# Two linked layers on eight cores: the output gates' bias added after the matmul instead of inside it, loads regrouped, and a new order of all stages

## The chip, the cores and the metric

The kernel runs on all 8 cores of one Trainium2 chip. Each core works alone on 4 of the 32 sequences, with its own copy of the weights; nothing is exchanged. The metric is the device time in microseconds of the slowest core. Engines are named as in the profile: PE is TensorE, PEld its weight loads, DVE VectorE, ACT ScalarE, POOL GpSimd, SP SyncE, which here only starts transfers.

## The reference

Cut to what matters, for `x` of 32 sequences x 256 tokens x 128 features:

```
x = x + layernorm(mlstm(layernorm(x)))
x = x + layernorm(ffn(layernorm(x)))

mlstm:  q, k/8, v = x@Wq.T, x@Wk.T, x@Wv.T         8 heads of 64
        i = exp(x@Wi.T + bi); f = exp(x@Wf.T + bf)   one gate a head and token
        o = sigmoid(x@Wo.T + bo)                    512 output gates a token
        C = f*C + i*v k^T; n = f*n + i*k            scan over the tokens
        h = (C q) / max(|n q|, 1) * o
        return layernorm(h) @ W_out.T

ffn, 2 layers: shift half the features by a token; q, k, v = h@wqkv; q and k
        normalised and rotated; attention in windows of 64; + o@wo;
        then shift, layernorm, a*gelu(g), @w2, + residual
```

The kernel has the recurrence in closed form: scores k·q times exp of differences of cumulated gates, masked to the lower triangle. All data are float32. The sigmoid is taken as tanh of half the argument, plus one, times one half.

## The kernel before

The features of a sequence are 2 tiles of 128 tokens. The `mlstm` stage and the two `ffn` layers are cut into named pieces: `x_stats`, `x_norm`, `x_turn` (statistics, normalisation and transpose of the input), `heads_k`, `heads_q`, `heads_v`, `heads_o` (projections), `gates`, `gate_bias` and `decays0/1` (gates for all four sequences at once, then exponentials), `weights0/1/2`, `heads_out0..3`, `outputs0/1`, `mlstm_project`, and in each layer `query`, `key`, `value`, `scores`, `probs`, `values`, `residual` and the three `mlp_up` and `mlp_down`.

The order is written out by hand: the table `SLOTS` gives each piece, for each of the four sequences, a number on each engine, and `walk` goes through them in rising order on each engine separately. A digit string `BANKS` says which of the 8 PSUM banks each use takes. Within an engine nothing passes anything else; across engines semaphores hold the order. So one waiting instruction holds all behind it on its engine.

In the first microseconds SP and ACT start the loads, each on its own queue. SP: `x_in` of sequences 0 and 2, `mw[:, 1]` (the key weights), `mw[:, 2]` (values), the bias rows, then the output weights, rotary tables and the layers' weights. ACT: `x_in` of 1, `cols` (small weights, among them those of the gates), `x_in` of 3, `mw[:, 0]` (queries), `mw[:, 3]` (output gates). DVE takes statistics of `x_in` (L1128), POOL makes the inverse deviation (L869, L870), DVE normalises (L1134, written to `th`), PE transposes (L472), ACT copies to `nT` (L962), and PE makes the keys (L509).

The bias `bo` of the output gates is added in PSUM. It is loaded as 128 x 4 numbers, DVE splits it into three bfloat16 parts (L1157 to L1160), three small transfers of SP place the parts as the first three rows of `bias3`, which POOL had set to zero (L822), and for each of the 8 gate tiles a second matmul multiplies `ones_bf` by `bias3` (L524) behind the projection (L521). ACT then takes the tanh out of each bank (L986).

Of the kernel before, what the change touches and what calls it, by code (L numbers as in the profile page):

```python
# [40 lines left out]
BIAS_ROWS = 128  # L41
# [20 lines left out]
        "picks": (None, None, None, (  0,), None),  # L62
        "split_biases": (None, None, (  9,), None, (  0,)),
        "masks": (None, None, None, (  5,), None),
        "fold_biases": (( 15,), None, ( 13,), None, None),
        "scale_weights": (None, None, None, (  6,), None),
# [3 lines left out]
        "x_turn": ((  2,   0,   4,   3), (  1,   0,   3,   2), None, None, None),  # L70
        "x_stats": (None, None, (  4,   0,   2,   1), (  3,   1,   4,   2), None),
        "heads_k": (( 10,   1,  41,   7), None, ( 12,  11,  33,  10), None, None),
        "x_norm": (None, None, (  6,   3,   7,   5), None, None),
        "heads_q": (( 11,   6,  48,  37), (  8,   4,  26,  20), None, None, None),
        "gates": ((  5,), None, (  8,), None, None),
        "gate_bias": ((  8,), (  5,), None, None, None),
        "decays0": (( 13,   9,  43,  30), (  9,   6,  23,  15), None, (  9,   7,  24,  17), None),
        "decays1": (( 17,  12,  55,  36), ( 10,   7,  36,  17), None, ( 11,  10,  29,  18), None),
        "heads_o": (( 19,  14,  67,  45), ( 13,  11,  40,  24), None, None, None),
        "heads_v": (( 23,  21,  71,  52), ( 14,  12,  44,  28), None, None, None),  # L80
# [9 lines left out]
        "head_stats": (None, None, ( 29,  28,  70,  61), ( 20,  15,  41,  36), None),  # L90
        "divide0": (None, None, None, ( 13,  12,  37,  30), None),
        "mlstm_project": (( 46,  40,  91,  83), None, ( 35,  30,  77,  66), ( 22,  19,  44,  39), None),
        "mlstm_residual": (None, None, ( 36,  32,  80,  71), ( 23,  21,  45,  42), None),
        "mlstm_out": (None, None, ( 39,  34,  82,  74), None, None),
        "divide1": (None, None, None, ( 16,  14,  38,  33), None),
    },
    1: {
        "value0": (( 63,  61, 111,  96), ( 35,  33,  82,  64), None, None, (  3,   2,   9,   1)),
# [167 lines left out]
def block_kernel(nc, x, mlstm_w, small, bias_rows, w_out_in, wqkv, wo, w1, w2, rotary, out):  # L266
    ctx = ExitStack()
    with ctx:
        def sb(name, shape, dt=F32):
# [166 lines left out]
        with nc.Block() as block:  # L436
# [1001 lines left out]
```

## Time and profile before

| | |
|---|---|
| time, median of 3 runs | 262.15 us (262.12 to 262.54) |
| time of the profiled execution | 261.97 us |
| its span, slowest core (core 4) | 259.9 us |
| spans of the 8 cores | 257.7 to 259.9 us |
| busy: PE, DVE, ACT, POOL | 240.3, 180.1, 179.4, 149.5 us |
| HBM read | 5.57 MB |

The span is from the first to the last instruction of a core, and the time has 2.1 us around it. A busy time counts an instruction from its start to its end, so that of PE holds also waits too short to show between pipelined matmuls.

### The profile page before, as it was taken

The page shows a single profiled execution, that of the slowest core. Times are in us where ns is not written, and L with a number is a line of the kernel's source. Part 1 is how long each engine was busy: PE and PEld are TensorE (multiplying, and loading weights), DVE is VectorE, ACT ScalarE, POOL GpSimd, SP SyncE. Part 2 cuts the span into 40 slices and gives each one's busy share as a digit, 9 for nine tenths or more (in the row PEclk, how much of TensorE's full clock was granted, in tenths as well). Part 3 has the DMA queues.
Part 4 walks back from the last instruction along what each step waited for, and adds up shares of the span by engine and source line. Part 5 has one row for each costly group of instructions (what it writes and reads, how often), then busy time and mean ns, then how long its engine had stood idle before and what let it go on. Part 6 is the DMA issues. An engine that isn't in the chain of part 4 may idle for free.

```text
span 259.9 us, 6288 instructions; the slowest of 8 cores (257.7 to 259.9 us)
## 1 busy us (share of the span) xinstructions
PE 240.3 (92%) x2442; PEld 179.8 (69%) x2442; DVE 180.1 (69%) x400; ACT 179.4 (69%) x558; POOL 149.5 (58%) x160
## 2 busy tenths in 40 slices
PE   0299999999999999999998999999999999999991
PEld 0178745997565588855796776678775597898881
DVE  2419145867798978998896456987565987544685
ACT  1016865460968947998678998588998698897440
POOL 4350650365436998859978323998621998743222
PEclk9999999999999999999999999999999999999999
DMA  6992000000000000013011000030200001300011
GB/s 110 350 318 79 1 3 3 5 0 0 3 0 3 0 4 3 4 31 70 11 24 30 4 0 3 0 74 9 45 0 3 0 3 29 76 4 10 13 40 40
DMA packets 7733, 9.11 MB, mean 35 GB/s; under 512 B 3736, under 2 KB 5400, under 8 KB 7576
## 3 DMA queue, kind: packets, MB, share of 16 engines
q1 hardware_dynamic: 6984, 7.79, 11.4%
q10 hardware_dynamic: 720, 0.93, 1.0%
q8 instruction: 19, 0.31, 0.5%
q14 instruction: 10, 0.08, 0.1%
HBM read 5.57 MB, written 0.52 MB: 23 GB/s over the span
## 4 chain that ended last, share of the span: by engine, by line
PE 77%; ACT 14%; DVE 4%; DMA 3%; issue 1%; ACTq 0%; POOLq 0%; POOL 0%; DVEq 0%
PE bank L614 14%; PE bank L604 8%; ACT work L1048 7%; PE bank L509 6%; PE bank L521 6%; PE bank L624 4%; PE bank L646 4%; PE bank L656 4%; PE bank L576 3%; PE bank L550 3%; DMA x_in<-x 3%; PE bank L668 3%; PE bank L690 3%; PE bank L679 2%; PE bank L680 2%; ACT L1073 2%
## 5 line engine op out<-in xcount | busy, mean ns | idle before, releaser
L906 POOL TENSOR_TENSOR rotr<-prod 128x1024 f32<-128x1024 f32 x16 | 37.9, 2367 | 22.5 <-DVE prod L1251 21.3
L1048 ACT ACTIVATE work<-bank,nbias 128x128 f32<-128x128 f32 x128 | 45.6, 387 | 4.6 <-DVE nbias L1266 4.6
L614 PE MATMUL bank<-wqkv_sb,work 128*128 128x512 f32 x96 | 46.3, 607 | 0.5 <-ACT work L1017 0.4
L1251 DVE TENSOR_TENSOR prod<-bank,rot 128x1024 f32<-128x1024 f32 x32 | 38.5, 1213 | 8.2 <-ACT sqr L1025 7.4
L922 POOL TENSOR_TENSOR work<-work,rden 128x1024 f32<-128x1024 f32 x16 | 30.3, 1897 | 15.6 <-DVE rden L1278 15.6
L916 POOL TENSOR_TENSOR rotr<-rotr,rs 128x1024 f32<-128x1024 f32 x16 | 30.4, 1902 | 6.1 <-ACT rs L1032 5.1
L1048 ACT ACTIVATION_READ_ACCUMULATOR work<-bank,nbias 128x1 f32 x128 | 29.1, 228 | 0.0
L1266 DVE TENSOR_REDUCE nbias<-bank 128x4 f32<-128x512 f32 x32 | 21.3, 680 | 9.3 <-PE bank L646 9.2
L614 PEld LDWEIGHTS bank<-wqkv_sb,work 128*128 128x128 f32 x96 | 16.5, 189 | 15.1 <-issue 13.2
L1025 ACT ACTIVATE sqr<-bank 128x512 f32<-128x512 f32 x32 | 19.0, 605 | 6.3 <-PE bank L614 6.1
L869 POOL TENSOR_SCALAR veps<-stats 128x2 f32<-128x2 f32 x24 | 4.6, 193 | 31.2 <-DVE stats L1128 30.9
L1003 ACT ACTIVATE work<-bank,src_bias 128x256 f32<-128x256 f32 x32 | 15.9, 497 | 6.4 <-PE bank L534 6.4
L1257 DVE TENSOR_REDUCE ss<-sqr 128x16 f32<-128x1024 f32 x16 | 19.4, 1210 | 0.2
L870 POOL TENSOR_TENSOR rstd<-veps,minus_half 128x2 f32<-128x2 f32 x24 | 16.7, 697 | 2.0
L509 PE MATMUL bank<-nT,mw 128*128 128x256 f32 x64 | 16.8, 415 | 0.5 <-ACT nT L962 0.5
L624 PEld LDWEIGHTS bank<-ident,rotr 128*128 128x128 f32 x128 | 14.4, 141 | 4.0 <-issue 3.7
L656 PE MATMUL bank<-ident,work 128*128 128x128 f32 x128 | 16.8, 274 | 0.1
L646 PE MATMUL bank<-kT,qT 64*64 64x128 f32 (+1 forms) x512 | 16.8, 258 | 0.0
L624 PE MATMUL bank<-ident,rotr 128*128 128x128 f32 x128 | 16.8, 275 | 0.0
L887 POOL TENSOR_SCALAR_AFFINE_SELECT work<-work 128x512 f32<-128x512 f32 x16 | 9.7, 636 | 12.2 <-ACT work L1004 12.1
L656 PEld LDWEIGHTS bank<-ident,work 128*128 128x128 f32 x128 | 14.4, 141 | 3.0 <-issue 2.2
L472 PE MATMUL bank<-ident,th 128*128 128x128 f32 x24 | 5.3, 327 | 12.0 <-DVE th L1134 12.0
(139 smaller groups left out, 578.2 us busy)
## 6 DMA issues: line engine op xcount, KB each, us to landing
work<-v SPq DMA_DIRECT2D x16, 128.0 KB, 2.3
wqkv_sb<-wqkv_in SPq DMA_DIRECT2D x1, 1536.0 KB, 11.0
w_sb<-w_in SPq DMA_DIRECT2D x1, 684.0 KB, 13.2
mw<-mlstm_w_in SPq DMA_DIRECT2D x2, 256.0 KB, 8.2
mw<-mlstm_w_in ACTq DMA_DIRECT2D x2, 256.0 KB, 8.9
wo_sb<-wo_in SPq DMA_DIRECT2D x1, 512.0 KB, 12.2
out<-stream SPq DMA_DIRECT2D x8, 64.0 KB, 1.6
stream<-stream SPq DMA_DIRECT2D x8, 56.0 KB, 2.1
```

The lines of the kernel that those rows point to most:

```text
L509: last = T.matmul(use.tile[:, e * SEQ:(e + 1) * SEQ], w[:, p2 * P:(p2 + 1) * P], nT[b][:, :], start=True, stop=True)
L604: last = T.matmul(use.tile[:, t * C:(t + 1) * C], hT[b, l][:, k, t * P:(t + 1) * P], w[:, k, :], start=(k == 0), stop=(k == 3))
L614: T.matmul(use.tile[:, :], sT[b][:, t * P:(t + 1) * P], wqkv_sb[:, l - 1, w * HD:(w + 1) * HD], start=True, stop=True))
L624: last = T.transpose(use.tile[:, k * P:(k + 1) * P], flat[:, k * P:(k + 1) * P], ident[:, :])
L646: last = T.matmul(outs[i][a:a + WINDOW, j, 0:n], q[:, t * P + a:t * P + a + WINDOW], k[:, at:at + n], start=False, stop=j == 3)
L656: last = T.transpose(use.tile[:, j * P:(j + 1) * P], probs[b][k][:, h, :], ident[:, :])
L906: g.tensor_tensor(rotr[j][:, :, :, :].rearrange("p w h (u e) -> p (w h) u e", u=2), first, second, ALU.add)\
L916: g.tensor_tensor(r, r, by, ALU.mult).then_inc(rot_ready[b].sem, 1)
L922: g.tensor_tensor(part, part, rsum[b][:, t, :].unsqueeze(2).broadcast_to([P, H, P]), ALU.mult)\
L1048: ins = A.activation(probs[b][t][:, h, :], use.tile[:, j * P:(j + 1) * P], ACT.Exp, bias=nbias[b][:, t, h:h + 1], accum_out=rsum[b][:, t, ...
L1251: V.tensor_tensor(prod[j][:, :, w, :, :], src, tab, ALU.mult).then_inc(use.free, 1)
L1266: V.tensor_reduce(nbias[b][:, t, i:H:2], wait_full(use)[:, :].rearrange("p (h t) -> p h t", h=4), axis=AXX, op=ALU.max, negate=True).then_ ...
```

## The change

The bias comes as one row of 512 numbers, and one transfer on SP spreads it over all 128 partitions (`gate_bias`, 128 x 512 float32). The splitting on DVE, the three small transfers, the memsets of `bias3` and `ones_bf` and the 8 matmuls of L524 are gone. A new piece on DVE, `gate_sums`, reads each gate bank, adds `gate_bias` and writes `th`; it frees the bank. ACT takes the tanh of both tiles in one instruction of 1024 columns, `th` to `th`, and signals `gate_ready`, for which `head_outputs` waits.

The loads are regrouped: SP starts `x_in` of sequence 0, then `mw` in the order 1 (keys), 0 (queries), 2 (values), then the bias; ACT starts `x_in` of 1, 2 and 3, then `cols`, then `mw[:, 3]`. All numbers of `SLOTS` and all of `BANKS` are new.

```diff
-        "split_biases": (None, None, (  9,), None, (  0,)),
-        "x_turn": ((  2,   0,   4,   3), (  1,   0,   3,   2), None, None, None),
-        "x_stats": (None, None, (  4,   0,   2,   1), (  3,   1,   4,   2), None),
-        "heads_o": (( 19,  14,  67,  45), ( 13,  11,  40,  24), None, None, None),
+        "x_turn": ((  3,   0,   2,   5), (  2,   0,   1,   3), None, None, None),
+        "x_stats": (None, None, (  3,   0,   2,   5), (  3,   0,   2,   4), None),
+        "heads_o": (( 18,  19,  52,  41), ( 12,  13,  33,  20), ( 14,  15,  40,  31), None, None),
...
                 def mlstm_token_heads(b, l, w, gate):
...
-                        last = T.matmul(use.tile[:, :], nT[b][:, t * P:(t + 1) * P], w, start=True, stop=not gate)
-                        if gate:
-
-                            last = T.matmul(use.tile[:, :], ones_bf[:, :], bias3[:, 0:HD], start=False, stop=True)
...
-                for b in (0, 2):
-                    sp.dma_start(x_in[b][:, :, :], xv[b]).then_inc(x_loaded[b].sem, 16)
-                for j in (1, 2):
+                sp.dma_start(x_in[0][:, :, :], xv[0]).then_inc(x_loaded[0].sem, 16)
+                for j in (1, 0, 2):
                     sp.dma_start(mw[:, j, :], mlstm_w[:, j, :]).then_inc(mw_loaded[j], 16)
-                sp.dma_start(bias_n[:, :], bias_rows).then_inc(bias_loaded, 16)
+                sp.dma_start(gate_bias[:, :], bias_row.broadcast_to([P, HD])).then_inc(bias_loaded, 16)
...
-                    for t, use in enumerate(made[b, l, "o"]):
-                        A.activation(th[b][:, t, :], wait_full(use)[:, :], ACT.Tanh, scale=0.5).then_inc(use.free, 1)
+                    for use in made[b, l, "o"]:
+                        act.wait_ge(use.free, use.value)
+                    A.activation(th[b][:, :, :], th[b][:, :, :], ACT.Tanh, scale=0.5).then_inc(gate_ready[b].sem, 1)
...
-                act.dma_start(x_in[1][:, :, :], xv[1]).then_inc(x_loaded[1].sem, 16)
+                for b in (1, 2, 3):
+                    act.dma_start(x_in[b][:, :, :], xv[b]).then_inc(x_loaded[b].sem, 16)
                 act.dma_start(cols[:, :], small).then_inc(gates_loaded, 16)
-                act.dma_start(x_in[3][:, :, :], xv[3]).then_inc(x_loaded[3].sem, 16)
-                for j in (0, 3):
-                    act.dma_start(mw[:, j, :], mlstm_w[:, j, :]).then_inc(mw_loaded[j], 16)
+                act.dma_start(mw[:, 3, :], mlstm_w[:, 3, :]).then_inc(mw_loaded[3], 16)
...
+                def gate_sums(b, l):
+                    once.wait(bias_loaded, 16)
+                    for t, use in enumerate(made[b, l, "o"]):
+                        V.tensor_tensor(th[b][:, t, :], wait_full(use)[:, :], gate_bias[:, :], ALU.add).then_inc(use.free, 1)
...
                 def head_outputs(b, l, t, g2):
...
+                    once.wait(gate_ready[b].sem, 1)
```

Three places show the new order. The names carry the sequence or bank as a digit. First DVE, from the first statistics on, before:

```order
L1128 BN_STATS stats1<-x_in1 128x6
L1128 BN_STATS stats3<-x_in3 128x6
L1128 BN_STATS stats2<-x_in2 128x6
L1134 TENSOR_SCALAR th1<-x_in1,stats1,rstd1 128x128 x2
L1128 BN_STATS stats0<-x_in0 128x6
L1134 TENSOR_SCALAR th3<-x_in3,stats3,rstd3 128x128 x2
```

and in the changed kernel:

```order
L1104 BN_STATS stats1<-x_in1 128x6
L1110 TENSOR_SCALAR th1<-x_in1,stats1,rstd1 128x128 x2
L1104 BN_STATS stats2<-x_in2 128x6
L1104 BN_STATS stats0<-x_in0 128x6
L1110 TENSOR_SCALAR th2<-x_in2,stats2,rstd2 128x128 x2
L1104 BN_STATS stats3<-x_in3 128x6
L1110 TENSOR_SCALAR th0<-x_in0,stats0,rstd0 128x128 x2
```

The normalisation of sequence 1 stood behind the statistics of 3 and 2 and now follows its own statistics directly.

Second PE, its first instructions (`nT1` is the transposed sequence 1; the first `mw` rows are keys), before:

```order
L472 MATMUL bank0<-ident,th1 128x128 x2
L509 MATMUL bank1<-nT1,mw 128x256 x2
L509 MATMUL bank2<-nT1,mw 128x256 x2
L472 MATMUL bank3<-ident,th0 128x128 x2
L472 MATMUL bank4<-ident,th3 128x128 x2
L472 MATMUL bank5<-ident,th2 128x128 x2
L491 MATMUL bank6<-nT0,cols 64x256
```

and in the changed kernel, where the second `mw` rows are queries:

```order
L463 MATMUL bank0<-ident,th1 128x128 x2
L500 MATMUL bank1<-nT1,mw 128x256 x2
L500 MATMUL bank2<-nT1,mw 128x256 x2
L463 MATMUL bank3<-ident,th2 128x128 x2
L463 MATMUL bank4<-ident,th0 128x128 x2
L500 MATMUL bank5<-nT1,mw 128x256 x2
L500 MATMUL bank6<-nT1,mw 128x256 x2
L463 MATMUL bank7<-ident,th3 128x128 x2
L482 MATMUL bank0<-nT0,cols 64x256
```

The first two pieces are the same; then the queries of sequence 1 moved ahead of the transpose of 3 and of the gates.

Third ACT, where the last output gates are taken (the tanh rows are those that write `th`), before:

```order
L1025 ACTIVATE sqr<-bank 128x512
L1030 ACTIVATE rs<-rs 128x16
L1032 ACTIVATE rs<-rs 128x16
L1025 ACTIVATE sqr<-bank 128x512
L1073 ACT_TABLE_LOAD
L986 ACTIVATE th<-bank 128x512 x2
L1025 ACTIVATE sqr<-bank 128x512
L1073 ACT_TABLE_LOAD
L1030 ACTIVATE rs<-rs 128x16
```

and in the changed kernel:

```order
L1002 ACTIVATE sqr<-bank 128x512 x2
L951 ACTIVATE qT<-bank 128x512 x2
L963 ACTIVATE th<-th 128x1024
L1049 ACT_TABLE_LOAD
L1007 ACTIVATE rs<-rs 128x16
L1009 ACTIVATE rs<-rs 128x16
```

The last tanh stood between two pieces that take logarithms and needed a table load on either side; now it stands ahead of the first of them. ACT has 9 table loads before and 7 in the changed kernel.

## Rows read from the trace of the kernel before

**Rows 1.** Spans and granted clock of three of the eight cores

```profile
core 4: 259.9 us, clock 0.999
core 5: 257.7 us, clock 0.998
...
core 7: 259.8 us, clock 0.997
```

**Rows 2.** Stretches, core 4: length; busy PE, PEld, DVE, ACT, POOL; PEclk; DMA; GB/s

```profile
12.00:15.70 3.70, 3.54 (x8) 2.75 (x9) 1.21 (x4) 0.10 (x1) 2.99 (x11) 1.00 1.02 370
...
30.00:110.00 80.00, 80.00 (x894) 57.14 (x896) 61.80 (x162) 53.82 (x147) 46.73 (x61) 1.00 0.01 2
110.00:190.00 80.00, 77.90 (x829) 57.60 (x822) 59.91 (x97) 67.41 (x236) 55.41 (x38) 1.00 0.11 25
190.00:260.00 70.00, 63.93 (x652) 51.48 (x650) 46.62 (x97) 48.56 (x153) 34.78 (x30) 1.00 0.08 20
...
80.00:90.00 10.00, 10.00 (x65) 5.33 (x64) 9.45 (x20) 9.62 (x23) 7.97 (x7) 1.00 0.01 2
```

**Rows 3.** Pieces of the chain that ended last: start us, us, what

```profile
1.72 7.88 DMA x_in<-x
...
52.80 1.73 PE bank L509 x8
...
140.10 2.90 ACT work L1048 x16
...
155.30 1.99 PE bank L614 x4
...
251.69 2.83 PE bank L690 x24
```

**Rows 4.** Timeline of the start: start us, us, engine line op [idle before]

```profile
3.89 0.43 DVE L1128 BATCH_NORM_STATS2 stats<-x_in 128x6 f32<-128x256 f32 x1 [2.10 <-DMA x_in<-x]
...
4.69 0.71 POOL L870 TENSOR_TENSOR rstd<-veps,minus_half 128x2 f32<-128x2 f32 x1
...
9.62 0.76 DVE L1128 BATCH_NORM_STATS2 stats<-x_in 128x6 f32<-128x256 f32 x2 [5.29 <-DMA x_in<-x]
...
10.29 0.58 DVE L1134 TENSOR_SCALAR th<-x_in,stats,rstd 128x128 f32<-128x128 f32 x2
...
12.16 3.78 PE L509 MATMUL bank<-nT,mw 128*128 128x256 f32 x8 [0.47 <-ACT nT L962]
...
17.11 1.94 PE L491 MATMUL bank<-nT,cols 128*64 128x256 f32 x8
```

**Rows 5.** `mw` on core 4: SP's two issues (first and last start), all four landings

```profile
L758 SPq DMA_DIRECT2D mw<-mlstm_w_in x2: 432/432/432, 1.7 to 2.2; - x2
...
DMA to landing us min/median/max: 7.7/8.7/9.0
```

**Rows 6.** Transfers: tile, queue, count, KB each, median us from issue to landing

```profile
x_in<-x SPq DMA_DIRECT2D x2, 128.0 KB, 3.5
...
cols<-small_in ACTq DMA_DIRECT2D x1, 141.0 KB, 4.3
```

**Rows 7.** PE's first instructions on core 5, then on core 7

```profile
8.94 0.66 PE L472 MATMUL bank<-ident,th 128*128 128x128 f32 x2 [8.94 <-DVE th L1134]
...
11.33 0.66 PE L472 MATMUL bank<-ident,th 128*128 128x128 f32 x2 [11.33 <-DVE th L1134]
```

**Rows 8.** PE timeline from a bias matmul to the next instruction: start us, us

```profile
28.51 0.38 PE L524 MATMUL bank<-bias,ones_bf 128*128 128x512 bf16 x1
28.73 1.02 PE L521 MATMUL bank<-mw,nT 128*128 128x512 f32 x2
```

**Rows 9.** Groups by line and form: busy us, mean ns | idle before

```profile
L1191 DVE TENSOR_TENSOR work<-bank,work 128x512 f32<-128x512 f32 x16 | 10.2, 682 | 6.8 <-PE bank L550 6.5 <-POOL work L887 0.4
...
L986 ACT ACTIVATE th<-bank 128x512 f32<-128x512 f32 x8 | 4.4, 622 | 0.0
...
L1073 ACT ACT_TABLE_LOAD x8 | 10.3, 1283 | 0.1
```

More of the change, by code:

```diff
@@ L40 @@
 NORM_SCALE = 256.0
-BIAS_ROWS = 128
 TABLES = {
@@ new lines @@
+        "x_stats": (None, None, (  3,   0,   2,   5), (  3,   0,   2,   4), None),
+        "heads_k": ((  9,   1,   7,  11), None, ( 12,   7,  10,  11), None, None),
+        "x_norm": (None, None, (  6,   1,   4,   8), None, None),
+        "heads_q": (( 15,   4,  50,  12), (  8,   5,  32,  11), None, None, None),
+        "gate_bias": ((  8,), (  4,), None, None, None),
+        "gates": ((  6,), None, (  9,), None, None),
+        "decays0": (( 14,  10,  39,  25), (  7,   6,  23,  15), None, (  9,   6,  26,  12), None),
@@ new lines @@
+        "decays1": (( 17,  13,  49,  26), ( 10,   9,  24,  17), None, ( 11,  10,  27,  13), None),
+        "heads_o": (( 18,  19,  52,  41), ( 12,  13,  33,  20), ( 14,  15,  40,  31), None, None),
+        "heads_v": (( 24,  27,  68,  47), ( 14,  16,  38,  26), None, None, None),
[9 rows of a table added]
+        "head_stats": (None, None, ( 33,  30,  70,  53), ( 19,  17,  40,  30), None),
+        "mlstm_project": (( 48,  45,  89,  71), None, ( 37,  34,  74,  57), ( 22,  20,  42,  33), None),
+        "divide0": (None, None, None, ( 15,  14,  36,  25), None),
@@ L263, in __init__, with block_kernel @@
         self.full, self.full_at = None, 0
-def block_kernel(nc, x, mlstm_w, small, bias_rows, w_out_in, wqkv, wo, w1, w2, rotary, out):
+def block_kernel(nc, x, mlstm_w, small, bias_row, w_out_in, wqkv, wo, w1, w2, rotary, out):
     ctx = ExitStack()
@@ L398, in block_kernel @@
         nrm_ready = counts("normalised_ready")
+        gate_ready = counts("output_gates_ready")
         hn_ready = counts("head_outputs_ready")
@@ L515, in mlstm_token_heads @@
                     once.wait(mw_loaded[2 + gate], 16)
-                    if gate:
-                        once.wait(bias3_ready, 16 * SPLIT)
-                        once.wait(zeros_ready, 1)
                     for t in range(NT):
                         use = claim((b, l, "o" if gate else "v"))
-                        last = T.matmul(use.tile[:, :], nT[b][:, t * P:(t + 1) * P], w, start=True, stop=not gate)
-                        if gate:
-                            last = T.matmul(use.tile[:, :], ones_bf[:, :], bias3[:, 0:HD], start=False, stop=True)
-                        full(use, to_act, last)
+                        last = T.matmul(use.tile[:, :], nT[b][:, t * P:(t + 1) * P], w, start=True, stop=True)
+                        full(use, to_dve if gate else to_act, last)
                 def spread_gates(b, l, pairs):
@@ L568, in mlstm_values @@
                     once.wait(zeros_ready, 1)
-                    wait_evacuated(made[b, l, "v"] + made[b, l, "o"] + made[b, l, f"weights{g2}"])
+                    wait_evacuated(made[b, l, "v"] + made[b, l, f"weights{g2}"])
                     if t == 1:
@@ L765, in _ @@
                 sp.dma_start(w2_sb[:, :, :, :], w2).then_inc(layer_loaded, 16)
-                def place_biases(b, l):
-                    sp.wait_ge(parts_ready, 1)
-                    sp.wait_ge(rows_zeroed, 1)
-                    for part in range(SPLIT):
-                        sp.dma_start(bias3[part:part + 1, :], bias_parts[:, part, :]).then_inc(bias3_ready, 16)
                 def move_rows(b):
@@ L1152, in zeros_and_ones @@
                     ins.then_inc(zeros_ready, 1)
-                def split_biases(b, l):
-                    dve.wait_ge(bias_loaded, 16)
-                    hi, mid, lo = (bias_parts[:, part, :] for part in range(SPLIT))
-                    link(V.tensor_copy(hi, bias_n[:, :]))
-                    link(V.tensor_tensor(bias_rest[:, :], bias_n[:, :], hi, ALU.subtract))
-                    link(V.tensor_copy(mid, bias_rest[:, :]))
-                    V.tensor_tensor(lo, bias_rest[:, :], mid, ALU.subtract).then_inc(parts_ready, 1)
                 def fold_biases(b, l):
@@ L1318, in _ @@
                     "heads_k": mlstm_k,
+                    "heads_o": gate_sums,
                     "weights0": lambda b, l: weigh0(b, l, 0),
```

91 lines of the change are left out of this document (39 added, 52 removed), and 120 rows, old and new, of the table SLOTS.

## The prediction

> **What bounds the kernel now.** I read the stretches first. From 30 to 110 us PE is busy 80.00 of 80 us; from 110 to 190 it is 77.90, and from 190 to the end, which is at 259.9, 63.93 [rows 2]. The last matmuls end at 251.69 + 2.83 = 254.5 us [rows 3]; the 5.4 us after them are the final residual, normalisation and store. So PE stands idle 2.1 us in 110 to 190, and 259.9 - 190 - 63.93 - 5.4 = 0.6 us from 190 to its last matmul. The other engines are below it everywhere but in places: at 80 to 90 us DVE has 9.45 and ACT 9.62 of 10 us [rows 2], and the chain goes through ACT from 140.10 to 155.30 us while PE has other work [rows 3]. What holds the end is PE's work from its start to 254.5 us.
>
> Then the start. The chain's first long piece is the load of `x_in`, 7.88 us from 1.72 on, so to 9.6 us [rows 3]. The timeline tells which one. DVE has the statistics of sequence 1 already at 3.89 us and POOL its inverse deviation at 4.69 + 0.71 = 5.40, but DVE's next instruction is the statistics of sequence 3, whose load is the third on ACT's queue; DVE waits 5.29 us until 9.62, does two, and normalises sequence 1 only at 10.29. The first keys are made on PE at 12.16 [rows 4]. PE loses some 5 us here to a load that its first piece doesn't need.
>
> Does an earlier start reach the end? The cores of this one execution answer it. PE starts at 8.94 us on core 5 and at 11.33 on core 7, 2.39 apart [rows 7]; their spans are 257.7 and 259.8, 2.1 apart [rows 1]. Behind the start the program has nearly a fixed length, 248.8 and 248.5 us. Nine tenths of that shift or more are seen at the end; what is missing of a tenth, 0.4 us on the gain below, is less than my bounds, and I leave it out.
>
> **The start, before and after.** In the new order DVE normalises sequence 1 directly after its statistics. From the normalisation's start (10.29) to the first keys (12.16) it is 1.87 us [rows 4]. With the deviation ready at 5.40, PE could make keys at 5.4 + 1.87 = 7.3 us. That is one bound: a gain of 12.16 - 7.3 = 4.9 us, if the key weights have landed. They are the second condition. They were third on SP's queue, issued at 1.70, and the shortest of the four `mw` transfers took 7.7 us to land [rows 5]; I take it for the keys: 9.4 us. If the new place brings nothing, keys start at 9.4 and the gain is 12.16 - 9.4 = 2.8 us. That is the other bound. Now they are second on SP's queue, with 128 KB less ahead, and issued when the second transfers were, about 0.5 us sooner. Transfers in that second place landed fast: `cols` of 141 KB 4.3 us after issue, and the two `x_in` of SP 3.5 us in the median [rows 6]; so from 1.2 us on, at 5.5 and near 5. The keys have 256 KB, twice that. Between 5.5 and 9.4 I take 8.3 us, nearer to the late end, since what was issued at 1.7 on either queue landed at 9.4 to 9.6 whatever its size. Gain 12.16 - 8.3 = 3.9 us.
>
> If the landing went by the bytes ahead on the queue, 384 KB with its own in place of 512, the keys would land after three quarters of the time, near 7 us, and the gain would be the full 4.9: 255.5 us in the end. The landings at 9.4 to 9.6 us of 128 and 256 KB alike fit it badly, and I give it 0.15. It is the rule of the Trainium skill, page DMA: Bandwidth & Descriptors, section Queues, rings and completion order, which has the queues of SP and ACT on the same 16 DMA engines, served in turn, each in its own ring's order.
>
> What is late next. The transposes of 2 and 0, behind the keys, need loads that are second on ACT's queue and first on SP's; the normalisation of 0 stands behind the statistics of 3, so at 9.6 + 0.4 or so, while PE gets there at 8.3 + 3.8 = 12.1. The queries' weights, third on SP, should land between 9.4 and 11 us and are wanted behind these transposes, past 12.5. `cols` is now fourth on ACT, behind 384 KB; and the query weights, which stood there before, took at most 9.0 us from issue [rows 5] and so landed at 11 to 12, and the gates are wanted at 8.3 + (17.11 - 12.16) + 1.7 = 15 us. So no further load binds. The bias spread over 128 partitions writes 256 KB where 2 KB were loaded, and is wanted on DVE near 25 us; it also delays the output weights, tables and layers' weights by the time of one `mw` transfer, at 370 GB/s [rows 2] 0.7 us, and none of those is wanted before 25 us. If that cover were gone, 0.7 us would be the price.
>
> **The matmuls.** Eight bias matmuls of 512 columns go. A record of 0.38 us overlaps the next one; the start to start time is 28.73 - 28.51 = 0.22 us [rows 8], and 8 of them are 1.7 us. All eight lie in stretches where PE is fully busy, so the whole of it counts.
>
> **DVE and ACT.** DVE gets eight additions of 128x512 from PSUM. The nearest row is the decay product of the same size, 682 ns [rows 9]: 8 x 0.68 = 5.5 us, less 0.7 us for the splitting. From 30 to 110 us DVE has 61.80 of 80 [rows 2], and half of the additions come ahead of 30 us. A bank is freed after 0.7 us, while PE takes 0.86 for the next projection. I cost it at nothing; without cover, it would be 4.8 us. ACT's eight tanh of 622 ns become four of 1024 columns, each at most twice as long, so between 0 and some 2 us less; three small transfers and their wait on SP go, which held nothing. The two table loads that go are 2 x 1.28 = 2.6 us of ACT [rows 9], next to the place where ACT has 9.62 of 10 us, but PE is fully busy there. I take 0, and 2.6 as a bound for a gain.
>
> **The new order behind the start.** Almost every piece stands elsewhere. What PE can win by a perfect order is its visible idle, 2.1 + 0.6 us, and the waits that the pipelined records hide. What it can lose has no row. I take 0, and 2.5 us to either side, about the visible idle.
>
> **The sum.** 261.97 us for the profiled execution - 3.9 - 1.7 = 256.4 us. The median of the runs is 0.2 us above that execution, which changes nothing here: 256.5 us. The measurement can tell 0.2%, or 0.5 us, from no change.
>
> **The rivals.**
>
> *The clock takes part back.* The first keys take 3.78 us for 8 records, 1.73 for 8 of the same later [rows 3, 4]: PE does its first work at half pace, as at 1.2 GHz rather than 2.4, though the granted clock is printed as 1.00 [rows 2]. PE had stood idle up to then. If an early start only means that PE works in pieces, waiting for keys and then for queries, more work falls into that phase: the eight records of the queries cost 2.0 us more and the transposes, at the same ratio, some 0.5. Then 256.5 + 2.5 = 259.0. For it: PE would do its first transposes at 6.2 us and wait 1.5 us or so for keys. Against: from the keys on nothing is missing. The Trainium skill, page TensorE: Matmul & The Clock Gate, section on the HAM clock gate, has the half rate as the resting state, released by sustained work and restored by idleness; the trace's 3.78 against 1.73 agrees.
>
> *The order also helps.* If the 2.6 us of table loads are felt and the hidden waits shrink, and the keys land early: 256.5 - 3 = 253.5. For it: ACT is on the chain for 15 us at 140. Against: PE is at work all through.
>
> *The start is not felt.* The shift is eaten by a later stall, such as a late `cols`. Then only the matmuls count, less a little: 261 to 262, within the measurement of no change at worst. Against it stand the eight cores.
>
> *Slower.* The stretch of 140.10 to 155.30 us, where the chain is ACT's alone, costs PE little now, since another sequence's matmuls fill it. If the new order leaves such a stretch without filling, PE stands for its 15.2 us less what little can be put there. From 5.6 us on, just over a third of the stretch, it eats all the gain; half of it gives 256.5 + 7.6 = 264.1 us. For it: the numbers of all pieces are new and the additions put DVE in front of the tanh, whose result `head_outputs` waits for. Against: the sequences keep their lead over each other, 0 and 1 ahead, 3, then 2.
>
> **How the numbers follow.** My forecast 0.66, of which 0.15 for the keys by bytes, with its own range 254.8 to 258.2 (3.9 by its bounds 2.8 and 4.9, and the order by a little less than its 2.5 us). Clock or a late load 0.11, order helps 0.12, start not felt 0.04, slower 0.07. The range of eight in ten reaches to both neighbours: 253.4 to 259.4 us. Faster by over 0.2%: the first three and half of the fourth, 0.90; within 0.2% 0.03; slower 0.07.
>
> **What would show it.** Right: PE's first keys between 7.3 and 9.4 us on the slowest core, with the wait for the load of `mw` instead of that of `x_in`; no L524; DVE busy near 185 us, ACT near 176; PE fully busy from 30 to 110 us again, and from its first keys to the end of its last matmul 242.4 - 1.7 = 240.7 us. It would be wrong if the keys land after 9.5 us, if PE's first full pace comes more than 7 us after its first keys, or if PE's idle from 110 us on grows beyond 5 us.

## The result, and the profile after

The changed kernel takes 0.9671 of the time of the kernel before, 95% interval 0.9623 to 0.9719. On the 262.15 us of before that is 253.5 us, 8.6 less, with the interval 252.3 to 254.8. The profiled execution took 254.44 us, against 261.97 before. It was the slowest of four: the others took 254.22, 252.98 and 252.90 us. All times of runs below are their ratio times 262.15 us; executions in which the cores of one die ran at a lower clock are left out, among them six of the eight with the matmuls put back. The expectations name times as they were measured, beside a kernel before of about 262.6 us.

First the spans after; the slowest core is core 0, 7.2 us below the slowest before [rows 1].

```profile
core 0: 252.7 us, clock 0.991
core 1: 250.5 us, clock 0.995
...
core 7: 249.9 us, clock 0.992
```

The stretches of core 0, columns as in [rows 2], and the whole span under them.

```profile
30.00:110.00 80.00, 79.89 (x899) 56.55 (x898) 70.00 (x177) 55.12 (x155) 49.29 (x66) 1.00 0.04 9
110.00:190.00 80.00, 79.48 (x843) 61.76 (x842) 56.60 (x100) 71.67 (x245) 55.22 (x34) 1.00 0.08 18
190.00:254.00 64.00, 54.84 (x605) 45.24 (x603) 40.97 (x87) 40.07 (x131) 33.37 (x29) 0.95 0.09 22
0.00:254.00 254.00, 236.03 (x2434) 180.45 (x2434) 180.04 (x403) 176.04 (x552) 149.04 (x159) 0.99 0.14 37
```

PE is still the busy engine. From 110 to 190 us it stands 0.5 us instead of 2.1. The clock of 0.95 in the third row is that of the end: up to PE's last matmul, at 246.2 us, it is 1.00. DVE has 8 us more work in 30 to 110 us than before and carries it. Then the start, on the same core.

```profile
3.60 0.43 DVE L1104 BATCH_NORM_STATS2 stats<-x_in 128x6 f32<-128x256 f32 x1 [1.95 <-DMA x_in<-x]
...
5.22 0.60 DVE L1110 TENSOR_SCALAR th<-x_in,stats,rstd 128x128 f32<-128x128 f32 x2 [1.19 <-POOL rstd L846]
...
7.10 3.78 PE L500 MATMUL bank<-nT,mw 128*128 128x256 f32 x8 [0.47 <-ACT nT L938]
...
12.06 0.43 DVE L1104 BATCH_NORM_STATS2 stats<-x_in 128x6 f32<-128x256 f32 x1 [2.78 <-DMA x_in<-x]
...
13.05 0.69 PE L463 MATMUL bank<-ident,th 128*128 128x128 f32 x2 [1.74 <-DVE th L1110]
...
13.53 3.15 PE L500 MATMUL bank<-nT,mw 128*128 128x256 f32 x8
...
16.82 1.94 PE L482 MATMUL bank<-nT,cols 128*64 128x256 f32 x8
```

The first keys begin at 7.10 us, 5.1 sooner than in [rows 4]. But the input of sequence 3 landed only for 12.06, its statistics stand ahead of the normalisation of 0, and PE waited 1.74 us for that. The gates begin at 16.82 instead of 17.11 us. They now have the queries of sequence 1 ahead of them, 1.7 us of work at full pace, so the start brings 0.3 + 1.7 = 2.0 us on the slowest cores. The queries took 3.15 us here, because six of the eight matmuls were slow again after the wait, 0.58 to 0.64 us a record instead of 0.38:

```profile
L500 PE MATMUL bank<-nT,mw x6: 581/634/635, 13.5 to 15.7; 128*128 128x256 f32 x6
```

On core 1 the keys themselves were late, as the wait of PE for `mw` shows.

```profile
6.49 0.66 PE L463 MATMUL bank<-ident,th 128*128 128x128 f32 x2 [6.49 <-DVE th L1110]
8.85 3.75 PE L500 MATMUL bank<-nT,mw 128*128 128x256 f32 x8 [1.70 <-DMA mw<-mlstm_w_in]
...
15.02 1.94 PE L482 MATMUL bank<-nT,cols 128*64 128x256 f32 x8
```

**A yardstick.** Each core's span less the start of its gates is what the program takes behind its start, its body. Before it is 259.9 - 17.11 = 242.8 us on core 4, and 242.8 to 243.2 on all eight, although their gates begin at 14.8 to 17.1. After it is 252.7 - 16.82 = 235.9 on core 0, and 235.3 to 236.1 on all; with the 1.7 us of queries, which moved out of it, 237.0 to 237.8. So one profiled run gives eight readings within 0.8 us, clear of the start. In the other kernels they spread over 0.4 to 1.5 us, and over 1.9 to 2.7 us in four of them, for reasons given below (a late bias, or the clock). The table has the medians, with the 1.7 us added where the new order is used.

| kernel | ratio [interval] | time | gates begin | body |
|---|---|---|---|---|
| before | 1 | 262.15 | 14.8 to 17.1 | 242.8 |
| before, bias matmuls left out | 0.9959 [0.9944, 0.9974] | 261.1 | 14.4 to 17.8 | 241.9 |
| before, two table loads fewer | 0.9999 [0.999, 1.0008] | 262.1 | 14.1 to 17.8 | 242.8 |
| before, new start on DVE | 0.993 [0.9913, 0.9947] | 260.3 | 11.8 to 15.3 | 243.6 |
| the same, and new queues | 0.9978 [0.9968, 0.9988] | 261.6 | 13.4 to 15.4 | 244.3 |
| new bias code, old order | 1.0143 [1.0125, 1.0162] | 265.9 | 14.6 to 17.9 | 247.0 |
| the same, one tanh later | 1.0057 [1.004, 1.0075] | 263.6 | 14.6 to 17.7 | 244.7 |
| after | 0.9671 [0.9623, 0.9719] | 253.5 | 14.5 to 16.8 | 237.4 |
| after, 8 matmuls put back | 0.9733 [0.9714, 0.9752] | 255.2 | 14.2 to 16.9 | 238.4 |
| after, one table load more | 0.9704 [0.9686, 0.9722] | 254.4 | 14.3 to 16.2 | 238.7 |
| after, two table loads more | 0.982 [0.9796, 0.9843] | 257.4 | 14.7 to 16.6 | 240.5 |
| after, old queues | 0.9702 [0.9689, 0.9714] | 254.3 | 14.2 to 16.1 | 237.4 |
| after, statistics of 3 later | 0.9653 [0.964, 0.9665] | 253.1 | 13.9 to 16.5 | 237.4 |
| the same, input of 3 on SP | 0.9666 [0.9649, 0.9682] | 253.4 | 13.5 to 15.2 | 237.6 |

The body fell by 5.5 us before rounding. PE's transposes of the layers' inputs show where: L483 on core 4 before, then L474 on core 0 after (duration in ns, then first and last start in us).

```profile
L483 PE MATMUL bank<-ident,stream x16: 272/273/332, 62.8 to 195.6; 128*128 128x128 f32 x16
...
L483 PE MATMUL bank<-ident,stream x16: 272/273/330, 64.7 to 197.3; 128*128 128x128 f32 x16
```

```profile
L474 PE MATMUL bank<-ident,stream x16: 272/273/330, 64.4 to 191.8; 128*128 128x128 f32 x16
```

(The first of the rows before is core 0's.) From the gates to the first of the sixteen it is 47.6 us on core 4 before and on core 0 after. From the first to the last, 132.6 to 132.8 us pass on either core of before, and 127.4 after. From there to the end of the last matmul it is 57.2 and 54.4 us. What follows the last matmul grew, from 5.4 to 6.5 us. From the gates to its last matmul PE stands visibly idle 2.7 us before and 1.9 after; the rest of what it gained lies where its records are closed.

### The profile page after: what moved, and what is told of

Same layout as the page of the kernel before. It is cut to its first block, busy times and chain, and to the rows that moved or that the text cites. A ratio compares the mean times of both kernels' runs of the same rounds, so it can differ in the third digit from the quotient of the medians.

```text
span 252.7 us, 6275 instructions; the slowest of 8 cores (249.9 to 252.7 us)
## 1 busy us (share of the span) xinstructions
PE 236.0 (93%) x2434; PEld 180.5 (71%) x2434; DVE 180.0 (71%) x403; ACT 176.0 (70%) x552; POOL 149.0 (59%) x159
## 4 chain that ended last, share of the span: by engine, by line
PE 67%; ACT 18%; DVE 6%; DMA 6%; issue 1%; SPq 1%; POOL 0%; ACTq 0%; DVEq 0%
PE bank L599 12%; ACT work L1025 8%; PE bank L589 6%; PE bank L509 6%; PE bank L500 5%; PE bank L641 4%; DMA x_in<-x 4%; PE bank L561 3%; PE bank L675 3%; PE bank L535 3%; PE bank L664 3%; PE bank L665 3%; PE bank L631 2%; PE bank L653 2%; PE bank L609 2%; DVE prod L1224 2%
## 5 line engine op out<-in xcount | busy, mean ns | idle before, releaser
L599 PE MATMUL bank<-wqkv_sb,work 128*128 128x512 f32 x96 | 46.9, 604 | 0.1
L1224 DVE TENSOR_TENSOR prod<-bank,rot 128x1024 f32<-128x1024 f32 x32 | 37.9, 1211 | 1.7 <-ACT sqr L1002 1.6
L599 PEld LDWEIGHTS bank<-wqkv_sb,work 128*128 128x128 f32 x96 | 16.2, 190 | 12.3 <-issue 10.9
L980 ACT ACTIVATE work<-bank,src_bias 128x256 f32<-128x256 f32 x32 | 16.9, 531 | 3.3 <-PE bank L519 3.3
L500 PE MATMUL bank<-nT,mw 128*128 128x256 f32 x64 | 18.3, 440 | 0.5 <-ACT nT L938 0.5
L609 PEld LDWEIGHTS bank<-ident,rotr 128*128 128x128 f32 x128 | 14.4, 141 | 4.3 <-issue 3.2
L641 PEld LDWEIGHTS bank<-ident,work 128*128 128x128 f32 x128 | 14.5, 140 | 4.2 <-issue 2.5
L631 PE MATMUL bank<-kT,qT 64*64 64x128 f32 (+1 forms) x512 | 16.8, 258 | 0.0
L609 PE MATMUL bank<-ident,rotr 128*128 128x128 f32 x128 | 16.8, 274 | 0.0
L1266 DVE SCALAR_TENSOR_TENSOR work<-bank,cols,th 128x256 f32<-128x256 f32 (+1 forms) x24 | 10.8, 475 | 7.8 <-ACT th L1038 7.6
```

The lines of the kernel that those rows point to most:

```text
L500: last = T.matmul(use.tile[:, e * SEQ:(e + 1) * SEQ], w[:, p2 * P:(p2 + 1) * P], nT[b][:, :], start=True, stop=True)
L599: T.matmul(use.tile[:, :], sT[b][:, t * P:(t + 1) * P], wqkv_sb[:, l - 1, w * HD:(w + 1) * HD], start=True, stop=True))
L609: last = T.transpose(use.tile[:, k * P:(k + 1) * P], flat[:, k * P:(k + 1) * P], ident[:, :])
L631: last = T.matmul(outs[i][a:a + WINDOW, j, 0:n], q[:, t * P + a:t * P + a + WINDOW], k[:, at:at + n], start=False, stop=j == 3)
L641: last = T.transpose(use.tile[:, j * P:(j + 1) * P], probs[b][k][:, h, :], ident[:, :])
L1224: V.tensor_tensor(prod[j][:, :, w, :, :], src, tab, ALU.mult).then_inc(use.free, 1)
```

## The experiments

### The price of the matmuls

The 8 matmuls put back into the changed kernel, with zeros:

```diff
+                        if gate:
+                            last = T.matmul(use.tile[:, :], ones_bf[:, :], zero_bf[:, :], start=False, stop=True)
```

> The changed kernel, with the eight extra matmuls of 512 bfloat16 columns put back behind the gate projections, now multiplying ones by zeros, so nothing of the result changes; loads, order and the vector additions stay. Theory A (PE bounds every stretch they stand in, each costs its start-to-start time): +1.7 us against the changed kernel's 253.6, so 255.3. Rival B (part of what the new order brought is that these matmuls also delayed the evacuation of the gate banks): +3 us or more, 256.6. Rival C (they hide in waits of PE that the trace counts as busy): +0.5 us or less.

And left out of the kernel before (L524 gone, `stop=True` at L521):

> The kernel before with its 8 bias matmuls simply left out, so that the bias of the output gates is missing; the splitting, the transfers, the order and the loads stay. It prices the matmuls apart from everything that took their place: the old order with the new bias code came out at 266.7 us, and at 264.2 us with one tanh later. Theory A: the matmuls cost what they occupy, 1.7 us: 260.6 us, a ratio of 0.991 to 0.995; then the additions on DVE and what waits for them cost 6 us and 3.5 us in those two kernels. Theory B: the matmuls filled time in which PE would have waited for ACT to free banks, and leaving them out brings under 0.5 us: 262 us or more, ratio 0.998 or above; then the old order was bound by more than PE, and the additions cost only 4 and 2 us.

The body grew by 1.0 us in the first and fell by 0.9 in the second; the times moved by 1.6 and 1.1 us, the first with an interval of over 1 us to either side. By its time the first fits Theory A; the second lies between its theories. The body decides: about 1.0 us, 0.13 for a matmul that occupies PE for 0.22 [rows 8]. Some 0.7 of the 1.7 us filled time in which PE would have waited.

### The new code in the old order

The changed kernel with the table of numbers, the banks and the queues of before; the additions are given places of their own on DVE:

```diff
-        "heads_o": (( 18,  19,  52,  41), ( 12,  13,  33,  20), ( 14,  15,  40,  31), None, None),
+        "heads_o": (( 19,  14,  67,  45), ( 13,  11,  40,  24), (15.5, 12.5, 53.5, 34.5), None, None),
```

> The bias code of the changed kernel (spread by its load, added by DVE, tanh in place) under the order and the banks of the kernel before, with the loads in their old order; the new additions on DVE stand at the places that PE's gate projections have. Theory A (the eight matmuls give their 1.7 us in any order and DVE's additions are hidden): 262.6 - 1.7 = 260.9. Rival B (in the old order DVE's additions delay it where it is 93% busy, at 70 to 90 us, and take the 1.7 us back): 262 to 264. Rival C (fewer instructions also free hidden waits): under 260.

It is 3.7 us slower than before, above all three theories, and 5.1 us in the body above the old kernel without its matmuls. Its timeline on core 1, by engine:

```profile
87.59 1.28 DVE L1159 TENSOR_TENSOR th<-bank,gate_bias 128x512 f32<-128x512 f32 x2
...
88.32 1.98 PE L509 MATMUL bank<-mw,nT 128*128 128x512 f32 x4 [1.14 <-DVE th L1159]
...
88.96 1.06 ACT L964 ACTIVATE th<-th 128x1024 f32<-128x1024 f32 x1 [3.55 <-DVE th L1159]
...
90.52 1.28 ACT L1051 ACT_TABLE_LOAD   x1
...
93.35 0.37 PE L623 MATMUL bank<-first_band,ident_bf 64*64 64x512 bf16 x1 [1.96 <-ACT kT L1019]
```

DVE had been at work almost without a break (one of 0.41 us in the 17 us before) and reached the additions at 87.59 us. ACT waited 3.55 us for the tanh, with a table load, logarithms and copies behind it, and PE then waited 1.96 us for one of these copies. In 80 to 110 us PE had 26.90 of 30 us. The next run moves that tanh alone:

```diff
-        "heads_o": (( 19,  14,  67,  45), ( 13,  11,  40,  24), (15.5, 12.5, 53.5, 34.5), None, None),
+        "heads_o": (( 19,  14,  67,  45), ( 13,  11,  44.5,  24), (15.5, 12.5, 53.5, 34.5), None, None),
```

> The old order with the new bias code, as in the run that came out at 266.7 us, with one number changed: ACT's tanh of sequence 2 stands 9 pieces' worth later (40 to 44.5). Theory A: the loss of 3.8 us against the kernel before comes largely from this one place. DVE's two additions of sequence 2 come at 87.6 us, 5 us behind the place where ACT wants their result, and ACT waited 3.5 us with all that stands behind the tanh; PE then lost 3.1 us in 80 to 110 us. With the tanh later, 263 to 265 us, a ratio to the kernel before of 1.000 to 1.008, and no wait of ACT for th above 1 us in 80 to 110 us. Theory B: the loss is DVE's 5.3 us of additions themselves, or the sum of many small shifts; then 266 to 267 us (1.013 or more) as before, although the wait is gone.

2.3 us came back (263.6 against 265.9), the same in the body, and no wait of ACT for `th` is left there. Theory A holds: 2.3 of the 3.7 us lost against the kernel before were one place. Part of that is the clock: behind the waits, 90 to 100 us had a granted clock of 0.83 on cores 0, 1, 4 and 6, with bodies of 247.5 to 247.9 us, and of 1.00 on the other four, with 245.9 to 246.5; with the tanh moved it is 1.00 on all eight. Still 2.8 us of body remain above the old kernel without its matmuls; they are what the new code cost in an order that was not made for it.

### Table loads

Two loads put ahead of the logarithms near 90 us of the changed kernel, then one:

```diff
+                    if (b, l, t) == (1, 1, 1):
+                        A.preload_act_table_set("exp_and_others")
+                        A.preload_act_table_set(tables[-1])
```

> The changed kernel with two table loads of ScalarE put back, one after the other, ahead of the logarithms of sequence 1's second tile in the first ffn layer, near 90 us, so ACT has 9 again. Theory A (PE is fully busy there, ACT's loads are hidden): within 0.5 us of 253.6. Rival B (ACT is late for PE there although PE shows no idle time): up to 2 x 1.28 = 2.6 us more, 256.2, which would be most of the gain that my sum lacks.

> The changed kernel with a single load of the table that is already in place, put ahead of the logarithms near 90 us, where two loads cost about 4 us. Theory A: ACT is the engine that PE waits for at this place and each load is felt with its 1.28 us and what it sets late: about 2 us, so 255.3 to 256 us, a ratio to the kernel before of 0.973 to 0.977. Theory B: the first 1.3 us are absorbed by the slack that PE's queue has there and only the second load was felt: 253.6 to 254.3 us, ratio 0.967 to 0.970.

And the other way round, the kernel before with two loads fewer:

```diff
-                        A.activation(th[b][:, t, :], wait_full(use)[:, :], ACT.Tanh, scale=0.5)
+                        A.activation(th[b][:, t, :], wait_full(use)[:, :], ACT.Exp if b == 2 else ACT.Tanh, scale=0.5)
```

> The kernel before, with the exponential in place of the tanh for the output gates of sequence 2 alone (part of the computation is changed); the table in place has it, so the two table loads around it are gone and ACT has 7, as in the changed kernel. Theory A (PE is fully busy at 84 to 89 us, the loads are hidden): within 0.5 us of 262.6. Rival B (they are felt, as the loads put back into the changed kernel cost 4 us): 1.3 to 2.6 us less, 260 to 261.3, and most of the gain that my sum lacks is explained.

In the old order two loads fewer are worth nothing, as its Theory A has it. In the new one the first load adds 1.3 us to the body, which is the load itself; the time grew by 0.9 us, at the upper end of Theory B, but the body says that the load is felt, as in Theory A. Two loads cost more than Rival B's 2.6 us. On core 4 with two:

```profile
90.11 1.28 ACT L1007 ACT_TABLE_LOAD   x1
...
91.40 1.28 ACT L1008 ACT_TABLE_LOAD   x1
...
92.70 0.21 ACT L1010 ACTIVATE rs<-rs 128x16 f32<-128x16 f32 x1
...
94.23 0.37 PE L623 MATMUL bank<-first_band,ident_bf 64*64 64x512 bf16 x1 [2.47 <-ACT kT L1021]
94.24 0.40 PE L623 MATMUL bank<-band,ident_bf 64*64 64x512 bf16 x1
```

PE waits 2.47 us, nearly the 2.59 from the first load to the logarithm, so there is next to no slack left at this place. The Trainium skill, page ScalarE: Activation LUTs, section What ACT_TABLE_LOAD costs, adds a drain to the load and comes to about 2.7 us a switch, by which two would be an estimated 5.3; the trace agrees with its 1283 ns for the load, but the whole of two is 2.59 us here.

The eight cores split over what follows the wait. 90 to 100 us on core 4 and on core 1:

```profile
90.00:100.00 10.00, 7.53 (x129) 6.12 (x127) 5.86 (x18) 5.27 (x13) 4.73 (x5) 0.83 0.12 26
```

```profile
90.00:100.00 10.00, 7.52 (x136) 5.62 (x134) 7.48 (x22) 6.86 (x23) 7.22 (x7) 1.00 0.10 22
```

The wait is the same, 7.5 of 10 us busy. On cores 0, 4 and 7 the granted clock then stood at the lower of its two levels for a time (0.83 in the mean), and their bodies are 239.7 to 240.1 us; on the other five it stayed at 1.00, with 237.6 to 239.1 (both without the 1.7 us added in the table). So a wait of 2.5 us costs PE some 1.5 us more when the clock falls behind it, and the slowest core sets the time. Together they come to the 3.9 us that two loads cost. The rule is on the page TensorE: Matmul & The Clock Gate of the Trainium skill, section on the HAM clock gate: idleness takes the clock to its half level. The trace agrees on three cores and not on five.

### The start

The kernel before with the new order of DVE and POOL in the start alone, then with the new queues too:

```diff
-        "x_stats": (None, None, (  4,   0,   2,   1), (  3,   1,   4,   2), None),
+        "x_stats": (None, None, (  2,   0,   4.5,   4), (  2,   1,   4,   3), None),
-        "x_norm": (None, None, (  6,   3,   7,   5), None, None),
+        "x_norm": (None, None, (  3,   1,   7,   5), None, None),
```

> The kernel before with one edit: on DVE and POOL sequence 1 is normalised directly after its own statistics, then 0, then 3 and 2. Loads, bias matmuls and all else stay. Theory A (the start was held by DVE's order): the keys come at about 9.4 us, with their weights, where they came at 12.2; 2.5 to 2.8 us less, 259.9. Rival B (PE then waits for sequence 3 at its transpose and loses it again): under 1 us, 261.8 or more.

> The kernel before with that edit on DVE and POOL and with the loads in the new order on both queues; bias matmuls and the order behind the start stay. Theory A of my forecast (start worth 3.9 us): 262.6 - 3.9 = 258.7. Rival B (the queues' order adds nothing or harms, as the old loads under the new order cost only 1 us): within 0.5 us of the run with the start's order alone, about 260.

With the order of DVE alone the gates begin at 11.8 us on the quickest core and 15.3 on the slowest, 1.8 us sooner than before, and the time fell by 1.8 us, which is near Theory A. But the quick cores gained nothing from more: core 5, with gates at 11.84 us, has a span of 257.2 and a body of 245.4. PE stands there for the output gates; the rows are its wait, and on core 2 the wait with the three small bias transfers (first and last issue, then us to landing):

```profile
24.84 1.10 PE L521 MATMUL bank<-mw,nT 128*128 128x512 f32 x2 [2.33 <-issue]
```

```profile
24.93 1.10 PE L521 MATMUL bank<-mw,nT 128*128 128x512 f32 x2 [2.26 <-issue]
...
L771 SPq DMA_DIRECT2D bias<-bias_parts x3: 589/601/697, 17.8 to 19.2; - x3
...
DMA to landing us min/median/max: 4.7/5.0/5.7
```

The last of the transfers is issued at 19.2 us, behind all the weights on SP's queue, and lands 5.7 us later, at PE's 24.9. The row names no releaser, but the four cores whose L521 waited by over 0.5 us (2, 5, 6 and 7) all go on 0.09 us after the last of the three has landed, and L521 stands behind a wait for them. The old kernel has a floor there, at a span near 257 us. The change has no such transfers.

The new queues on top of it lose 1.3 us, which neither theory had. Core 2, the slowest:

```profile
7.30 3.37 PE L509 MATMUL bank<-nT,mw 128*128 128x256 f32 x8 [0.71 <-DMA mw<-mlstm_w_in]
...
13.80 0.69 PE L472 MATMUL bank<-ident,th 128*128 128x128 f32 x2 [2.91 <-DVE th L1132]
14.74 0.69 PE L472 MATMUL bank<-ident,th 128*128 128x128 f32 x2 [0.25 <-DVE th L1132]
15.36 3.68 PE L491 MATMUL bank<-nT,cols 128*64 128x256 f32 x8
```

The keys start early, PE runs dry waiting for another sequence, and the gates take 3.68 us where they took 1.94 [rows 4]. That is the rival of the clock, in full. In the changed kernel it is there in part: 3.15 us for the queries on core 0, as shown above, where core 1 takes 1.9.

The changed kernel with the queues of before, and two that mend its start:

> The changed kernel with the loads issued in the order of the kernel before on both queues (SP: x of 0 and 2, keys, values; ACT: x of 1, small weights, x of 3, queries, gates); the table of the order stays new. Theory A (most of the start's gain is DVE's order, which no longer holds sequence 1 behind sequence 3; the queue order moves the key weights): keys on PE from 7.3 at the earliest but near 9.5 us with the key weights, queries late at 11.2; time 254.5 to 256. Rival B (the queue order is what counts): back to over 257. Rival C (putting x of 3 and the small weights behind did harm that the keys' lead only makes up): within 0.5 us of 253.6 or faster.

```diff
-        "x_stats": (None, None, (  3,   0,   2,   5), (  3,   0,   2,   4), None),
+        "x_stats": (None, None, (  3,   0,   2,   6), (  3,   0,   2,   4), None),
-        "x_norm": (None, None, (  6,   1,   4,   8), None, None),
+        "x_norm": (None, None, (  5,   1,   4,   8), None, None),
```

> The changed kernel with one swap on DVE: the normalisation of sequence 0 stands ahead of the statistics of sequence 3. In the changed kernel's slowest core x of 3 landed at 12.0 us, DVE waited for it, and PE then waited 1.74 us for the transpose of 0 and did the queries at half pace (3.15 us, not 1.9). Theory A (that wait and what follows set the slowest core): the slowest core comes down to the others, 1.5 to 2 us less than in executions with such a late load, a median near 252.5. Rival B (x of 3 is needed at once behind it anyway, for its own transpose ahead of the gates): PE waits there instead, within 0.5 us of 253.6.

```diff
+                    if j == 1:
+                        sp.dma_start(x_in[3][:, :, :], xv[3]).then_inc(x_loaded[3].sem, 16)
...
-                for b in (1, 2, 3):
+                for b in (1, 2):
```

> The changed kernel with two changes to its start: DVE takes the statistics of sequence 3 behind the normalisation of 0, and the input of sequence 3 is second to last on the other queue, on SP directly behind the key weights, ahead of the queries. ACT's queue has the inputs of 1 and 2, then the small weights. Theory A: PE's start is set on the slowest core by the keys (9.75 us there) and by the input of 3 behind the query weights; with fewer bytes ahead of the small weights on ACT, and the gates still waiting for the input of 3, the gates on PE start within 15.5 us on every core and the median is 252.5 to 253.3 us, ratio 0.962 to 0.965. Theory B: the transfers of both queues share what bandwidth there is and the query weights now land later, so PE waits for them instead: 253.6 to 254.5 us, ratio 0.967 to 0.970.

The old queues cost 0.8 us, inside the interval of the changed kernel, so their price is not settled. But they show that it was the new queues that made the input of 3 late. Here is ACT's queue on core 0 after, where it is the last of the three to land, and then the same transfer on core 5 with the old queues, the latest of all eight cores:

```profile
L1042 ACTq DMA_DIRECT2D x_in<-x x3: 408/453/459, 0.8 to 1.7; - x3
...
DMA to landing us min/median/max: 2.8/5.9/10.3
```

```profile
L1044 ACTq DMA_DIRECT2D x_in<-x x1: 451/451/451, 1.7 to 1.7; - x1
...
DMA to landing us min/median/max: 7.9/7.9/7.9
```

Issued at 1.7 us both times, it landed at 9.8 to 12.0 us over the cores of the changed kernel, and at 7.4 to 9.6 with the old queues under the same order. ACT's own queue had nearly the same bytes ahead of it, 256 and 269 KB. SP's had 384 KB ahead of its third transfer instead of 256, which is the likelier reason; no run changes that alone.

Both mended starts lie inside the interval too. In the second all gates begin by 15.2 us, 1.6 sooner than after. Its profiled execution took 253.37 us, 1.1 less than that of after, but by the ratios the time is no better; its bodies reach 236.6 us against 236.1. In both, Theory A named the right wait, and the gain that it gave is not seen. With the statistics of 3 out of the way, in the first of the two, the slowest core waits for the keys:

```profile
9.75 3.75 PE L500 MATMUL bank<-nT,mw 128*128 128x256 f32 x8 [2.73 <-DMA mw<-mlstm_w_in]
```

## Why the prediction was right, and where its sum was not

The time of 253.5 us lies in the range, at its low edge, and 3.0 under the predicted value; the likeliest case, with its own range from 254.8, missed it, and the case "the order also helps" named 253.5. That it came out inside is luck in part: the edge, 253.4, is 0.1 us away, the interval of the measurement reaches below it, and the misses of the terms partly cancel. The terms:

**The start, 3.9 us: measured 2.0.** That PE would begin at the deviation plus 1.87 us was right, and so was the place of the keys: 7.10 us on core 0, 8.85 on core 1, both inside the bounds of 7.3 and 9.4 or just ahead, the later ones behind the load of `mw`. On four cores the key weights landed at 6.3 to 6.9 us, which is what the case "by the bytes ahead" gave, and on the other four at 8.7 to 8.9. What failed is the sentence on the normalisation of 0, ready "at 9.6 + 0.4 or so". It took the landing of the input of 3 from the old queues; with the new ones it landed up to 2.4 us later, as shown above. And the hole it made put the queries into half pace. The start does reach the end, as the eight cores said: all bodies after lie within 0.8 us.

On the slowest core the wait for `mw` that I had named as a sign was not there; it waited at the next piece.

**The matmuls, 1.7 us: measured 1.0.** "The whole of it counts" was wrong by 0.7 us; closed records of PE do not mean that PE has no wait.

**The additions and the tanh, nothing: not so in the old order, and not measured apart in the new one.** In the old order they cost 5.1 us of body, 2.8 with one tanh moved. The working looked at the busy sum of DVE and at how fast a bank is freed. It did not look at what stands behind ACT's tanh while that waits for DVE, at 80 to 90 us, where [rows 2] show DVE at 9.45 of 10 us. The rival "slower" had this mechanism, at another place.

**The order, 0 with 2.5 to either side: measured -4.5 with the additions in it.** The body went from 241.9 without the matmuls to 237.4. Against the same code in the old order, with its one bad place mended, it is 244.7 to 237.4, or 7.3 us. The bound was taken from PE's visible idle, 2.7 us, with nothing for the hidden waits that the same paragraph names, and that is the step which failed most. The visible idle fell by under 1 us; most of what the order won lies inside stretches where PE's records are closed. Against it stands the end behind the last matmul, which the sum took as fixed at 5.4 us and which grew by 1.1. The table loads are up to 2.6 us of the gain, as the first of them is felt in full in the new order; yet in the old order they are worth nothing, so they can't be told apart as a cause. Which pieces hold the other 4.7 us stays open, but for 0.94 us named under the signs. The new order with the old bias code was not tried, nor the new banks by themselves.

**The signs.** No L524, ACT at 176.0 us, PE all but closed from 30 to 110 us: as named. From the first keys at 7.10 us to the end of the last matmul I gave 240.7; it is 243.25 + 2.91 - 7.10 = 239.1, with the hole of the start in it. One sign of being wrong did come on core 0: its matmuls reach full pace only at 16.1 us, 9.0 behind the first keys, where I had allowed 7.

```profile
243.25 2.91 PE L675 MATMUL bank<-w_sb,work 128*128 128x128 f32 x24
```

DVE's 185 us came out in the old order with the new code (184.4), but 180.0 in the changed kernel. 2.9 of the 4.4 us are one group, the normalisation of the layers' stream, 7.7 us in the kernel before and in the old order with the new code, and 4.8 after; first before, then after:

```profile
L1134 DVE TENSOR_SCALAR th<-stream,stats,rstd 128x128 f32<-128x128 f32 x16 | 7.7, 522 | 3.4 <-POOL rstd L870 3.4
...
134.88 2.69 DVE L1134 TENSOR_SCALAR th<-stream,stats,rstd 128x128 f32<-128x128 f32 x2
...
135.14 2.35 POOL L906 TENSOR_TENSOR rotr<-prod 128x1024 f32<-128x1024 f32 x1 [1.05 <-PE bank L624]
...
137.72 0.41 PE L472 MATMUL bank<-ident,th 128*128 128x128 f32 x2 [0.94 <-DVE th L1134]
```

```profile
L1110 DVE TENSOR_SCALAR th<-stream,stats,rstd 128x128 f32<-128x128 f32 x16 | 4.8, 342 | 3.1 <-POOL rstd L846 3.1
```

Two of these are 0.60 us elsewhere. Here the second has a record of 2.44 us, which starts with POOL's L906 and ends 0.08 us behind it, and PE waits 0.94 us for its result, just ahead of ACT's stretch from 140 us [rows 3]. A second such record, near 178 us, has 0.8 us too much and again ends 0.08 us behind a L906. All eight cores of all seven profiles in the old order have these two; in the new order none of these normalisations meets that instruction of POOL, and none is long. So DVE's busy time held waits too, and it waited until POOL was through. No run takes POOL's instruction away, so that the two are coupled is read from these coincidences.

**The sum.** -2.0 for the start of the slowest cores, -1.0 for the matmuls and -4.5 for the rest by the medians of the bodies are 7.5 us in all. The profiled executions differ by 261.97 - 254.44 = 7.5, but their slowest spans by 7.2, so the agreement is good to some 0.3 us and not better. The ratio gives 8.6; the other 1.1 us lie in executions of which there is no trace. Two terms were too large by 2.6 us together and one too small by 4.5. "The start is not felt" was true in one sense that it didn't mean: in the old kernel, early cores meet the late bias.

## What to carry to other kernels

Subtracting the start of a fixed piece from each core's span turns one profile of eight cores into eight readings of the rest, fine enough for 1 us where they agree within 0.8 us, as before and after do. A piece that is handed from one in-order engine to another costs what stands behind the receiver, so look at the giver's load at that minute and not at its sum; the same code came out 3.7 us slower or 8.6 us faster by the order, the banks and the queues alone (2 us of the difference are the start). An engine whose records are closed can still hide several microseconds of waits, so its visible idle is no bound for what an order can give. When loads are regrouped, count what the other queue has ahead as well as the transfer's own.

## What the runs showed of the hardware

The same wait of 2.5 us in the same run was followed by the lower clock on three cores and not on five, and cost some 1.5 us more where it was. With the new code in the old order, behind waits of 1.14 and 1.96 us, it was four and four. A wait of 1.18 us, with one table load, left the clock of 90 to 100 us at 1.00 on all eight. The same third transfer of ACT's queue landed at 9.6 us at the latest with 256 KB ahead of the third on SP's queue, and at 12.0 with 384. A DVE record of a normalisation that is 0.34 us long elsewhere ran to 2.44 us until POOL's instruction had ended. A table load took 1.28 us and the next instruction followed at once, and the tanh of 1024 columns takes nearly as long as two of 512:

```profile
L1049 ACT ACT_TABLE_LOAD x6 | 7.7, 1283 | 0.1
...
L1157 DVE TENSOR_TENSOR th<-bank,gate_bias 128x512 f32<-128x512 f32 x8 | 5.3, 682 | 0.9 <-PE bank L509 0.8
L963 ACT ACTIVATE th<-th 128x1024 f32<-128x1024 f32 x4 | 4.3, 1170 | 1.7 <-DVE th L1157 1.7
```

Four of 1170 ns are 4.3 us, and eight of 622 were 4.4 [rows 9]. The addition at 682 ns is as it was priced.
